# Rows x + h of a four-layer graph network: summed by TensorE in the first convolution in place of VectorE in the second

### What is the reference?

```python
def rgcn(x, src, dst, edge_attr, W, root, bias, num_nodes):
    msg = 0
    for r in range(8):
        msg = msg + (x @ W[r])[src] * edge_attr[:, r][:, None]
    agg = segment_sum(msg, dst)
    return agg + x @ root + bias

# layer 0, on x and h = relu(layernorm(x))
out = gelu(layer_norm(h, ln1_g, ln1_b));   out = rgcn(out, ..., W1, root1, b1)
out = gelu(layer_norm(out, ln2_g, ln2_b)); out = rgcn(out, ..., W2, root2, b2)
x = x + (out + h)
h = relu(layernorm(x))                     # input of layer 1
```

### What was edited?

The first convolution loads x + h and adds it in TensorE's accumulator to the own term, by one product with the identity matrix over all 512 columns, after the four products by `root2`. The second convolution no longer loads x + h, and writes sums + own straight into `x_h`.

```diff
@@ RootRows
-    def product(self, pe, at):
+    def product(self, pe, at, added=None, fix_added=None):
...
-        rows_times(pe, at, self.ps, self.rows_t[at.s], self.weight[:, :], self.bias).then_inc(*self.pe_r.did("ps"))
+        last = rows_times(pe, at, self.ps, self.rows_t[at.s], self.weight[:, :], self.bias)
+        if added is not None:
+            out, rows = (self.ps[:, 0, :], fix_added) if at.fix else (self.ps[:, :, :], added[at.s][:, :, :])
+            last = pe.matmul(out, self.g.ident[:, :], rows, start=False, stop=True, skip_group_check=True)
+        last.then_inc(*self.pe_r.did("ps"))
@@ first_convolution
+        old, got_old = w.slots("old", [P, B, D]), w.moves("got_old", 1)
...
+                def load_old(at):
+                    if at.has(SLOTS):
+                        sp.wait_ge(*root.pe_r.after(at.back(SLOTS), "ps"))
+                    sp.dma_start(old[at.s][:, :, :], columns_of(by_slot, T)[:, at.columns(), D:2 * D]).then_inc(*got_old.did(at))
...
-                batches(g.turns, (lambda at: own.load(sp, at), 0), (lambda at: r.carry.store(sp, at), 5), (store, 8),
-                        (store_own, 9))
+                batches(g.turns, (lambda at: own.load(sp, at), 0), (lambda at: r.carry.store(sp, at), 5), (store, 8),
+                        (load_old, 5), (store_own, 9))
...
+                def product_z(at):
+                    if at.fix:
+                        pe.wait_ge(own.got_fix, 16)
+                    else:
+                        pe.wait_ge(*got_old.after(at))
+                    root.product(pe, at, old, own.own_fix[:, D:2 * D])
+
...
-                        (lambda at: products(at, 2), 1), (lambda at: root.product(pe, at), 8, 1), (tails, 4, 1))
+                        (lambda at: products(at, 2), 1), (product_z, 8, 1), (tails, 4, 1))
@@ second_convolution
-        own = OwnRows(w, g, r, own_table, 2)
-        old, x_h = w.slots("old", [P, B, D]), w.slots("x_h", [P, B, 2 * D])
-        old_fix = w.sb("old_fix", [P, 2 * D])
+        x_h = w.slots("x_h", [P, B, 2 * D])
+        own = OwnRows(w, g, r, own_table, x_h)
...
-                        (store, 7), (store_kv, 9), (load_old, 0))
+                        (store, 7), (store_kv, 9))
...
-                    own.add(dve, at, lambda a: [])
+                    own.add(dve, at, lambda a: [stored.after(a.back(SLOTS)), norm.applied.after(a.back(SLOTS), "rows")]
+                            if a.has(SLOTS) else [])
-
-                def new(at):
-                    dve.wait_ge(*own.dve_c.after(at, f"conv{at.last}"))
...
-                    dve.tensor_tensor(x_h[at.s][:, 0:at.n, 0:D], own.conv[at.s][:, 0:at.n, :], before,
-                                      ALU.add).then_inc(*dve_x.did("new"))
...
-                        (lambda at: r.add_relations(dve, at), 0), (new, 3, 1), (stats, 3, 1),
+                        (lambda at: r.add_relations(dve, at), 0), (stats, 3, 1),
```

More of the change, by code:

```diff
@@ L1187, with __init__ @@
 class OwnRows:
-    def __init__(self, w, g, relations, table, n_conv=SLOTS):
+    def __init__(self, w, g, relations, table, conv):
         self.g, self.r, self.table = g, relations, table
         self.own, self.own_fix = w.slots("own", [P, B, D]), w.sb("own_fix", [P, table.shape[-1]])
-        self.conv = w.slots("conv", [P, B, D], n=n_conv)
+        self.conv = conv
         self.got, self.got_fix = w.moves("got_own", 1), w.sem("got_own_fix")
@@ L1218, in add @@
                 dve.wait_ge(*self.r.dve_s.after(at, f"sum{j}"))
-            dve.scalar_tensor_tensor(self.conv[at.s][:, j, :], sums, at.field(self.g, j, END), own,
+            dve.scalar_tensor_tensor(self.conv[at.s][:, j, 0:D], sums, at.field(self.g, j, END), own,
                                      ALU.mult, ALU.add).then_inc(*self.dve_c.did(f"conv{j}"))
@@ L1228, in first_convolution @@
         r = Relations(w, g, by_node, 1 + D, weights, gain, offset, sums_table)
-        own = OwnRows(w, g, r, by_slot)
+        own = OwnRows(w, g, r, by_slot, w.slots("conv", [P, B, D]))
+        old, got_old = w.slots("old", [P, B, D]), w.moves("got_old", 1)
         root = RootRows(w, g, "root", *own_next)
@@ L1326, in _, with second_convolution @@
                         (lambda at: norm.add_eps(dve, at), 3, 1))
-def second_convolution(nc, g, z_table, own_table, by_slot, weights, gain, offset, w_kv, b_kv, sums_table, x_h_table,
+def second_convolution(nc, g, z_table, own_table, weights, gain, offset, w_kv, b_kv, sums_table, x_h_table,
                        kv_table):
@@ L1344, in second_convolution @@
         norm = Norm(w, "norm")
-        got_old, stored, stored_q = w.moves("got_old", 1), w.moves("stored", 1), w.moves("stored_kv", 1)
-        loaded, got_fix, put = w.sem("wide_loaded"), w.sem("got_old_fix"), w.sem("put")
+        stored, stored_q = w.moves("stored", 1), w.moves("stored_kv", 1)
+        loaded, put = w.sem("wide_loaded"), w.sem("put")
         pe_h, pe_q = w.steps("pe_h", "x_ps"), w.steps("pe_kv", "kv0", "kv2")
         act_h, act_q = w.steps("act_h", "h_t"), w.steps("act_kv", "kv0", "kv2")
-        dve_x = w.steps("dve_x", "new")
         with nc.Block() as block:
@@ L1358, in _ @@
                     wide_bias.load(sp, b_kv[k], (2 + k) * D)
[L1360 to L1363, removed]
                 def store(at):
@@ L1390, in _ @@
                 own.load_fix(pool)
-                r.carry.row(pool, by_slot, old_fix).then_inc(got_fix, 16)
                 batches(g.turns, (gather, 0), (lambda at: r.add_aside(pool, at), 4), (rooted, 7, 1), (inverse_root, 0))
@@ L1478, in conv, with stats @@
                         r.carry.add(dve, r.t_ps[:, 0, :])
-                    own.add(dve, at, lambda a: [])
-                def new(at):
+                    own.add(dve, at, lambda a: [stored.after(a.back(SLOTS)), norm.applied.after(a.back(SLOTS), "rows")]
+                            if a.has(SLOTS) else [])
+                def stats(at):
                     dve.wait_ge(*own.dve_c.after(at, f"conv{at.last}"))
[L1483 to L1490, removed]
-                    dve.tensor_tensor(x_h[at.s][:, 0:at.n, 0:D], own.conv[at.s][:, 0:at.n, :], before,
-                                      ALU.add).then_inc(*dve_x.did("new"))
-                def stats(at):
-                    dve.wait_ge(*dve_x.after(at, "new"))
                     norm.take_stats(dve, at, x_h[at.s][:, :, 0:D])
                 batches(g.turns, (lambda at: r.add_up(dve, at), 3), (conv, 3, 1),
-                        (lambda at: r.add_relations(dve, at), 0), (new, 3, 1), (stats, 3, 1),
+                        (lambda at: r.add_relations(dve, at), 0), (stats, 3, 1),
                         (lambda at: norm.make_shift(dve, at), 4, 1), (lambda at: norm.aggregate(dve, at), 3, 1),
@@ L2774, in graph_layers @@
         x_h, keys_values = table("x_h", 2 * D), table("keys_values", 2 * D)
-        second_convolution(nc, g, z2, own2, embedded, a["L0_gnn_W2"], a["L0_gnn_ln2_g"], a["L0_gnn_ln2_b"],
+        second_convolution(nc, g, z2, own2, a["L0_gnn_W2"], a["L0_gnn_ln2_g"], a["L0_gnn_ln2_b"],
                            [a["L1_gnn_Wk"], a["L1_gnn_Wv"]], [a["L1_gnn_bk"], a["L1_gnn_bv"]], sums_b, x_h, keys_values)
```

### What does the profiler show before the change?

One profiled execution on the slowest core, in us unless ns is written; L12 is line 12 of the kernel. 1 busy time (PEld: TensorE's weight loads), 2 busy tenths in 40 slices (PEclk: granted clock), 3 DMA queues, 4 the chain that ended last, 5 costly groups with the idle time before them and its releaser, 6 DMA issues. The chain is left out here.

```text
span 8708.6 us, 114536 instructions
## 1 busy us (share of the span) xinstructions
PE 6269.8 (72%) x26613; PEld 3973.3 (46%) x26613; DVE 6769.6 (78%) x24458; ACT 3793.4 (44%) x9345; POOL 5136.5 (59%) x4958
## 2 busy tenths in 40 slices
PE   4466666388888799997672677769999899956300
PEld 1133333277776677775441444435555344434200
DVE  9988888499999799996657899966666799967400
ACT  0054545245555355554331566655555455544200
POOL 0078888555554666653772677764443566567677
PEclk9888888699999899998555899989999899977755
DMA  0033333433333455554762444446665566567533
GB/s 12 19 107 109 111 111 109 81 102 122 123 124 123 132 176 175 178 181 164 199 202 77 148 158 159 156 131 191 190 191 174 173 208 211 196 222 250 178 106 103
DMA packets 1057247, 1280.57 MB, mean 147 GB/s; under 512 B 275017, under 2 KB 639906, under 8 KB 1056450
## 3 DMA queue, kind: packets, MB, share of 16 engines
q1 hardware_dynamic: 927570, 992.83, 35.5%
q0 software_dynamic: 129008, 280.42, 11.4%
HBM read 600.34 MB, written 672.43 MB: 146 GB/s over the span
## 5 line engine op out<-in xcount | busy, mean ns | idle before, releaser
L353 POOL DMA_INDIRECT unit_a_rows<-h,src_of_edge x400 | 388.5, 971 | 467.8 <-DVE unit_a_sums L339 368.1
L1132 PE MATMUL second_y_ps<-second_weights,second_rows_t 128*128 128x256 f32 x2400 | 601.6, 389 | 17.7 <-DVE second_messages L1175 17.6
L924 PE MATMUL sort_at_ps<-sort_free,sort_hi_t 128*128 128x400 f32 x800 | 430.7, 627 | 232.2 <-DVE sort_place L851 232.0
L1175 DVE SCALAR_TENSOR_TENSOR second_messages<-second_y_ps,record,second_messages 128x128 f32<-128x128 f32 x2000 | 543.2, 341 | 53.4 <-PE second_y_ps L1132 52.2
L1132 PE MATMUL first_y_ps<-first_weights,first_rows_t 128*128 128x256 f32 x2400 | 563.0, 384 | 3.7 <-DVE first_messages L1175 3.6
L1175 DVE SCALAR_TENSOR_TENSOR first_messages<-first_y_ps,record,first_messages 128x128 f32<-128x128 f32 x2000 | 534.0, 341 | 1.4 <-PE first_y_ps L1132 1.0
L1132 PEld LDWEIGHTS second_y_ps<-second_weights,second_rows_t 128*128 128x128 f32 x2400 | 465.3, 195 | 90.6 <-DVE second_messages L1175 23.8
L1132 PEld LDWEIGHTS first_y_ps<-first_weights,first_rows_t 128*128 128x128 f32 x2400 | 450.7, 191 | 84.2 <-DVE first_messages L1175 25.5
L1544 POOL DMA_INDIRECT scores_kv<-keys_values,src_of_edge x400 | 401.7, 1004 | 121.9 <-issue 104.5
L353 POOL DMA_INDIRECT unit_b_rows<-unit,src_of_edge x400 | 402.5, 1006 | 115.5 <-issue 115.2
L353 POOL DMA_INDIRECT evolved_rows<-scaled,src_of_edge x400 | 398.0, 995 | 121.9 <-issue 114.6
(11 more groups left out here) (532 smaller groups left out, 19966.4 us busy)
## 6 DMA issues: line engine op xcount, KB each, us to landing
x_h<-second_x_h SPq DMA_DIRECT2D x100, 512.0 KB, 4.7
keys_values<-second_kv SPq DMA_DIRECT2D x100, 512.0 KB, 5.5
sums_wide<-unit_a_sums SPq DMA_DIRECT2D x100, 384.0 KB, 2.4
z_by_node<-sort_out SPq DMA_DIRECT2D x100, 258.0 KB, 4.1
sort_rows<-in_x SPq DMA_DIRECT2D x100, 256.0 KB, 3.0
first_own<-embedded SPq DMA_DIRECT2D x100, 256.0 KB, 3.2
sums_a<-first_sums SPq DMA_DIRECT2D x100, 256.0 KB, 3.5
z<-first_out SPq DMA_DIRECT2D x100, 256.0 KB, 4.1
```

What stands on the lines that cost most here:

```text
L353: pool.indirect_dma_start(out=slots[at.s][:, j, 0:width], out_offset=None, in_=table[:, :], in_offset=bass.IndirectOffsetOnAxis(ap=numbers ...
L924: pe.matmul(at_ps[j % 2][:, :], hi_t[at.s][:, j, :], free[j % 2][:, :], start=True, stop=False)
L1132: last = pe.matmul(self.y_ps[h][:, k, :, :], self.rows_t[at.s][:, c + k, :], self.weights[:, a:b, :], start=True, stop=True, skip_group_ch ...
L1175: dve.scalar_tensor_tensor(message, self.y_ps[h][:, k, rel - a, :], at.field(self.g, j, rel), so_far, ALU.mult, ALU.add).then_inc(*self.dv ...
```

### What were the times without the change?

| | |
|---|---|
| time, median of 3 runs | 8704.76 us (8699.83 to 8708.2) |
| profiled execution, own time | 8710.35 us |
| profiled execution, span | 8708.6 us |
| VectorE, TensorE busy over the span | 6769.6 us (78%), 6269.8 us (72%) |
| first convolution, stretch 2400 to 2600 us: TensorE, VectorE, ScalarE busy | 174.96, 195.78, 109.55 us |
| the same stretch: granted clock, share of the DMA engines, traffic | 1.00, 0.38, 121 GB/s |
| second convolution, stretch 3400 to 3600 us: TensorE, VectorE, ScalarE busy | 185.05, 186.70, 101.33 us |
| the same stretch: granted clock, share of the DMA engines, traffic | 0.98, 0.53, 179 GB/s |

### Faster or slower?

The kernel needs nearly the same time, 0.47% less.

| | before | after |
|---|---|---|
| time, median of 5 runs each | 8704.76 us (8699.83 to 8709.14) | 8665.19 us (8652.78 to 8670.54) |
| ratio of the times, 95% interval | | 0.9953 (0.9938 to 0.9967) |
| span of the profiled execution | 8708.6 us | 8668.7 us |
| TensorE's transposes into `second_x_ps`, first to last start | 2939.4 to 4092.8 us | 2937.3 to 4046.5 us |
| first row gather of the next pass | 4110.6 us | 4064.3 us |

The change saves about 40 us, 0.47% (0.33% to 0.62%), where 60 us were forecast. The traces put the saving in the second convolution: its transposes for `second_x_ps` span 1153.4 us before and 1109.2 us after, 44 us less. In the first convolution the relations' additions on VectorE run for 1069.4 us before (1739.5 to 2808.9) and 1068.9 us after (1741.2 to 2810.1).

A forecast was written before the change was run, and what follows sets the result against it. It took an 11.56 us loop through VectorE, ScalarE and TensorE to bound the second convolution, and VectorE the first. 71 us less 8 and 3 gave 60, so 8704.8 - 60 = 8645 us, range 8626 to 8675.

The forecast's parts named there:

- VectorE's addition leaves a closed loop of the batch: Second convolution: a batch turns in an 11.56 us loop through VectorE, ScalarE and TensorE; the change takes the addition out.
- its whole 0.71 us leave it: Second convolution: the addition holds VectorE 0.71 us to the statistics' start; all vanishes, so 100 batches give 71 us.
- TensorE would not give the saving back: Second convolution: TensorE's one wait, 0.79 us for ScalarE's scaled rows, loses 0.71 us, just short of being the limit.
- the removed load brings nothing: Second convolution: dropping the load of x + h saves nothing, since nothing in the batch waits for it.
- the batches with GpSimd's power operation lose the saving, 8 us: Eight to eleven batches stretched by GpSimd's 6.74 us operation: GpSimd sets the pace, so some 8 us are lost.
- the first convolution absorbs the load and the product with the identity: First convolution, VectorE the limit: TensorE's 1.31 us wait absorbs the 0.92 us product; the load has buffers and time.
- The 3 us allowed for jitter and the pass's end: Whole kernel: an allowance of 3 us taken off the forecast saving.
- The sum: Whole kernel: 71 - 8 - 3 = 60 us saved, so 8704.8 - 60 = 8645 us.
- The way named for the other side: First convolution: identity product or its wait exceeds 1.31 us slack, each batch grows 1 us, 8745 us; slower, chance 0.05.

### Why the prediction came true in its direction and missed in its size

**The cause of the measured gain.** The kernel became 39.6 us faster. In the traces the second convolution is 44 us shorter, and the largest part, some 26 us, comes from a wait that became shorter in its ordinary batches. There GpSimd adds its messages just when VectorE is to compute the norm's shift, and the shift ends 0.02 us after GpSimd's add, with the addition (3312.40 against 3312.38 us) and without it (3886.99 against 3886.97 us). Without VectorE's addition beside it GpSimd's add takes 1.27 us in place of 1.57, and that sets the batch: 11.57 us became 11.26 us. With GpSimd's add left out of the changed kernel the shift took 0.15 us instead of 0.74 and the batch 10.67 us, 0.59 us less. With the shift moved ahead of the statistics and of GpSimd's add, which is all that was altered in the changed kernel, it took 0.15 us too, and the kernel 8622.7 us instead of 8665.2. The other 17 us come from nine batches with a long operation of GpSimd, most of it with TensorE's clock; they are told below.

**That VectorE's addition leaves a closed loop of the batch**: right. The loop did run through VectorE, ScalarE and TensorE as said. A second loop, through VectorE and the buffers of its messages, was only some 0.1 us shorter (11.46 against 11.57 us, by inference) and held the addition too.

**That its whole 0.71 us leave it**: wrong, and this is the step of the sum that failed. It gave 71 us for 100 batches; the ordinary batches gained 0.31 us each, some 26 us for 83. The prediction counted the shift among VectorE's own work; before, it took 0.32 us and looked like work. More than half of that was waiting: where nothing holds it, it takes 0.15 us. With GpSimd's add left out of both kernels, the same removal is worth 0.73 us a batch and 68 us in all, which shows that the 0.71 us were well measured and that the hold took the rest: it was 0.17 us before and 0.59 us after, and 0.31 + 0.42 = 0.73 us. A sign of it was in the trace before: in the first convolution, with no addition ahead of it, GpSimd's add took 1.27 us and the shift 0.74 us. The Trainium skill ("SBUF — State Buffer", section "SBUF: two separate sides") states that a VectorE operation with two inputs in SBUF and a GpSimd operation that reads SBUF share ports of which the first to start has the use for its whole length, while the other is blocked. The shift has two such inputs, and the trace agrees for GpSimd's add: in both kernels every held shift ended 0.01 to 0.04 us after it. It does not agree for GpSimd's power operation, beside which four two-input operations of VectorE took their usual 1.12 us; there the measurement decides.

**That TensorE would not give the saving back, since it waits 0.79 us for ScalarE**: right. After the change it still waits 0.48 us, and it did not stop the batch from falling to 10.75 us with the shift moved.

**That the removed load brings nothing**: in the trace before no operation waits for it; no run separated it.

**That the batches with GpSimd's power operation lose the saving, 8 us**: wrong in sign. They gained more than the others: eight fell from 14.6 to about 12.5 us, one from 13.1 to 12.5, 17 us in all. There GpSimd's add comes too late to meet the shift (0.14 us in both kernels), so the addition counts nearly in full: 0.64 us where the clock did not differ. The larger part, some 12 us, goes with the granted clock. Before, it fell to 0.50 for about 3 us in those eight, behind a wait of TensorE; in the one shown it is 0.58 and 0.57 over two stretches of 2 us, and eight products took 3.57 us. After, it stayed at 1.00 and they took 2.16 us. The one batch before that kept its clock took 1.47 us less than the eight. TensorE's wait just ahead is 1.28 to 1.29 us in the nine batches before and 1.29 to 1.63 us after, no shorter, so why the clock fell in one kernel alone is not settled. With the shift moved in the kernel before, where that wait is 2.2 us, it fell in all nine; with the shift moved in the changed kernel, where it is 1.4 to 1.8 us, in none. The Trainium skill ("TensorE: Matmul & The Clock Gate", section "What's actually happening") states that the clock is set by how busy the engine has been recently. The rows agree in that in these batches the clock fell just behind a wait, but no run here separates its causes.

**That the first convolution absorbs the load and the product with the identity, 0.92 us by estimate**: right. The product took 0.86 us of TensorE's time in a batch, TensorE's wait fell from 1.31 to 0.45 us, and with both left out the kernel took 8663.4 us against 8665.2. The 3 us allowed for jitter and the pass's end stand in no run; this difference of 1.8 us is within the spread of either kernel.

**The sum** was 71 - 8 - 3 = 60 us. In the traces the second convolution is 44 us shorter from its first to its last transposes for `second_x_ps`: some 26 us in 83 ordinary batches, 17 us in nine with the power operation, the rest at its two ends. The median of the whole kernel fell by 39.6 us; the later passes vary by several us from trace to trace. Two misses in opposite directions, about 45 us too much for the ordinary batches and 25 us too little for the nine, kept the time of 8665.2 us within the range, and that was luck. The way named for the other side, a first convolution bound by TensorE, did not occur.

### What carries over to other kernels?

When an operation is removed from an engine, look at the next operation of that engine and at what the other engines run beside it: a tiny operation that lasts several times its shortest time can be a wait in disguise, and then it takes up the time set free. Here 0.59 us of such a wait (0.74 against 0.15) was worth more than the change itself once two stages were exchanged, 42.5 us against 39.6. The exchange alone, in the kernel before, gave nothing that could be measured (8700.3 against 8700.1 us): a second loop only 0.10 us shorter still held the addition, and the batches with the power operation took 5.6 us more. Two near-equal loops have to be shortened together.

The same hold stands in the first convolution of both kernels, where the shift takes 0.74 us too and VectorE is busy 196 of 200 us; no run moved it there.

### What did the runs show of the hardware?

- VectorE's shift of 128x4 elements takes 0.14 to 0.16 us where GpSimd's add does not overlap it and up to 0.74 us beside GpSimd's add of two 128x512 tiles, then ending 0.01 to 0.04 us after it. It goes the other way too: that add takes 1.27 us alone, 1.57 us where VectorE's 0.68 us addition began 0.23 us before it, and 1.65 us where it began 0.17 us before it; in both it ended 1.12 to 1.14 us after VectorE's addition.
- GpSimd's power operation over 128x40 elements, 6.75 us long, does not hold VectorE in this way, though it too reads SBUF. Timeline before, while it runs:

```profile
3276.34 6.75 POOL L1388 TENSOR_TENSOR inverse_root<-degree,power 128x40 f32<-128x40 f32 x1
...
3276.67 1.12 DVE L1219 SCALAR_TENSOR_TENSOR second_conv<-second_sums,record,second_own 128x128 f32<-128x128 f32 x4
...
3286.66 3.24 DVE L339 SCALAR_TENSOR_TENSOR second_sums<-second_sums,record,second_messages 128x128 f32<-128x128 f32 x4
...
3288.48 1.27 POOL L1100 TENSOR_TENSOR second_messages<-second_messages,second_aside 128x512 f32<-128x512 f32 x1
```

  Four two-input operations ran beside it in their usual 1.12 us. What it does is to make GpSimd late for its next add, which then fell on VectorE's running sums and stretched four of them from 1.51 to 3.24 us; after the change it fell on the four operations that add the own rows, 2.9 us in place of 1.14 in most of these batches.
- A product of a 128x128 float32 tile with 512 columns costs TensorE 0.86 us at full clock, and a wait of 1.28 to 1.29 us in TensorE was followed in the trace before by a granted clock of 0.50 for about 3 us in eight of nine batches, while one of 1.29 to 1.63 us was followed in the trace after by a clock of 1.00 in all nine.
